# Layer-0 rows of the second network: TensorE transposes replaced by VectorE block transposes

## The chip, the cores and the metric

The kernel runs on 1 core of a Trainium2 chip. The metric is the device time in microseconds of one execution; the median of several executions is taken. The engines are TensorE (PE in the profile; PEld is its weight load, PEq, DVEq and so on an engine's sequencer), VectorE (DVE), ScalarE (ACT), GpSimd (POOL) and SyncE (SP), which here issues every DMA.

## The reference, cut to what matters

`x` is (128, 64, 384) float32, `adj` (128, 64, 64) of zeros and ones. Two small graph networks of two layers each follow one another, each with a residual and a layer norm:

```
x = layernorm(x + net0(x, adj))          # "gated" network
x = layernorm(x + net1(x, adj))          # "softmax" network, the second one
# one layer of net1, per graph of 64 nodes:
u    = h @ h.T / sqrt(384);  a = softmax(u) * adj;  attn = a / (sum(a) + 1e-10)
ctx  = (attn*upper) @ (h@wl.T + bl) + diag(attn) * (h@ws.T + bs) + (attn*lower) @ (h@wr.T + br)
h    = relu(layernorm(ctx) * g + beta)
```

Every product wants `h` with features on the partitions (`ht`). In layer 0 of net1, `h` is the output of net0 (`x1`, kept in HBM with tokens as rows), so it has to be turned. In layer 1, `h` is computed on the chip and turned from there.

## The kernel before, in words

The 8192 tokens go in 8 passes of 1024; a pass is two streams of 512 tokens (4 tiles of 128 tokens, 8 graphs). In net1 a pass has four units: units 0 and 1 are layer 0 of streams 0 and 1, units 2 and 3 are layer 1. Each matrix is split into a high part and a rest (`_hi`, `_lo`), and a product is three products of such parts. Pass 0 is written out, passes 1 to 6 are a loop on every engine, pass 7 is written out. The order of each engine's work is written by hand; semaphores tie the engines together.

One unit of net1 on TensorE (`one_pass`, L1165): `fold_parts` completes the scores of the unit (L1120, L1123); then twelve value products `values(0..11)` (L1143: 4 tiles x 3 weight matrices, 9 matmuls each), each into one of four PSUM banks; in layer 1 the exponentials are turned after value 3 (L1131). After value 8 come blocks 0 and 1 and after value 9 block 2 of `turn_block` for the next unit (L1104: 4 transposes of 128x128 each, from `x_in` when the next unit is of layer 0, from `z` when it is of layer 1). After value 11 come the next unit's scores (L105, they wait for `ht_ready`) and the four `contexts` of this unit (L1155, six matmuls each), of which number t waits for `v_lo` of tile t.

Beside it: VectorE adds the bias to each value and so frees its bank (`biased_value`, L1438), multiplies the exponentials with masks (L1450), makes the rest of `ht` (`turn_lo`, L1417) and the rest of the probabilities (L1455), adds up the diagonal (`own_probability`, L1460), and in units 3 and 0 also adds the residual of the stream that has just left layer 1 and takes its statistics (L1515, L1521 to L1530); then it reads the contexts out (`contexts_out`, L1472, L1475) and ends with `final_offset` (L1534). ScalarE takes, in this order for a unit: `exponentials` (L1220, L1226), `values_hi(0)` (L1238), `normalise` of the unit before (L1252), `values_hi(1)`, `probabilities_hi` (L1233), `values_hi(2)`, three `turn_out` for the next unit (L1201 in layer 0), `values_hi(3)`, `copy_part` (L1213). Where a stream has left layer 1 it takes `final_normalise` (L1244) before the exponentials, and that waits for L1534. GpSimd takes the rests of the values (`values_lo`, L1330, eight a unit), the diagonal (L1341), and in units 3 and 0 also gain and shift of the stream that left layer 1 (L1354, L1356, four each).

`score_ps` are two PSUM banks: a unit's scores lie there until its exponentials are done, and the next unit's scores are written at the end of the unit. `turn` are two further banks.

Net0 has its own program. Its last unit starts net1: `next_turn(0)`, `next_turn(1)` before its values, `next_turn(2)` after value 2 (L392, matmuls at L401), with `next_turn_out` on ScalarE (L461) and `next_turn_lo` on VectorE (L712), and then net1's first scores (`next_scores`, L405). While net0's last stream is finished, unit 0 of pass 0 of net1 runs already; VectorE's order for that stretch is written out from L1600.

SyncE loads `x_in` (rows of `x1`: 128 partitions x 4 tiles x 384 features), a pass ahead, and copies it within SBUF to `x_res` for the residual (L1062).

Of the kernel before, what the change touches and what calls it, by code (L numbers as in the profile page):

```python
# [14 lines left out]
P = 128  # L15
NT = 4
# [4 lines left out]
BIG = 1e30  # L21

# [28 lines left out]
class Shared:  # L51
# [3 lines left out]
    def __init__(self, nc, ctx, H, layers):  # L55
        self.H = H
        self.KO = KO = H // P
        self.HC = H + 2

        def sb(name, shape, dt=F32):  # L60
            return ctx.enter_context(nc.sbuf_tensor("b_" + name, shape, dt))

        self.const = sb("const", [P, C_ALL])

        self.w_hi = sb("w_hi", [P, layers, 3, KO, H], F32R)
        self.w_lo = sb("w_lo", [P, layers, 3, KO, H], F32R)


        self.x_in = [sb(f"x_in{s}", [P, NT, H]) for s in range(STREAMS)]
        self.a_tr = [sb(f"a_tr{s}", [P, NT, P]) for s in range(STREAMS)]  # L70
        self.ht = [sb(f"ht{s}", [P, KO, 2, TOK], F32R) for s in range(STREAMS)]
        self.z = [sb(f"z{s}", [P, NT, self.HC]) for s in range(STREAMS)]

        self.bias = sb("bias", [P, 3, layers, H])
        self.gain_f = sb("gain_f", [P, KO])
        self.shift_f = sb("shift_f", [P, KO])
        self.gain = sb("gain", [P, H])
        self.shift = sb("shift", [P, H])
# [12 lines left out]
        self.adj_loaded = [ctx.enter_context(nc.semaphore(f"b_adj_loaded{s}")) for s in range(STREAMS)]  # L91

# [17 lines left out]
def gated_layers(nc, ctx, sh, x, x_t, adj, adj_t, w_left, w_right, w_lin_t, b_lin, ln_a, ln_b, table, x1,  # L110
# [21 lines left out]
    x1_v = x1.rearrange("(i s t p) h -> i s p t h", s=STREAMS, t=NT, p=P)  # L132
    adj_v = adj.rearrange("(i s t b) r c -> i s b r t c", s=STREAMS, t=NT, b=2)
    adj_t_v = adj_t.rearrange("(i s t b) r c -> i s b r t c", s=STREAMS, t=NT, b=2)

    with ExitStack() as overlaid:
# [98 lines left out]
        def sync_program(sp):  # L235
# [35 lines left out]
            def one_pass(i, last):  # L271
                for s in range(STREAMS):

                    wait(sp, summed, i * (STREAMS * NT) + (s + 1 - STREAMS) * NT)
                    sp.dma_start(x_res[s][:], x_v[i, s]).then_inc(res_loaded[s], 16)
                    sp.wait_ge(x_split, (i * STREAMS + s + 1) * KO)
                    if not last:
                        load_x(i + 1, s)
                    else:
                        sp.wait_ge(stored[s], 16 * 2)  # L280
                        sp.dma_start(x_in[s][:], x1_v[0, s]).then_inc(sh.x_loaded[s], 16)
                for s in range(STREAMS):
# [15 lines left out]
            def next_weights(n):  # L298
                sp.dma_start(next_stage[n % 2][:], next_w[n][0].rearrange("(k p) o -> p k o", p=P))\
                    .then_inc(next_stage_in[n], 16)  # L300
# [29 lines left out]
        def tensor_program(pe):  # L330
# [62 lines left out]
            def next_turn(k):  # L393

                pe.wait_ge(sh.x_loaded[0], 16)
                if k < 2:
                    pe.wait_ge(turn_read, nth(PASSES - 1, UNITS - 1, KO, KO - 1))
                else:
                    pe.wait_ge(sh.ht_ready, k - 1)
                for t in range(NT):  # L400
                    mm = pe.transpose(turn[k % 2][:, t * P:(t + 1) * P], x_in[0][:, t, k * P:(k + 1) * P], eye)  # L401
                mm.then_inc(sh.turned, 1)

# [43 lines left out]
        def scalar_program(act):  # L447
# [4 lines left out]
            def next_weight_hi(n):  # L452
                act.wait_ge(next_stage_in[n], 16)
# [238 lines left out]
        def vector_program(dve):  # L692
# [16 lines left out]

            def next_turn_lo(k):  # L710
# [121 lines left out]
            def up_to_contexts(i, unit, last, s):  # L832
# [86 lines left out]
def softmax_layers(nc, ctx, sh, gated, x1, adj_t, w_nbr_t, table, out):  # L919
# [20 lines left out]
    x_v = x1.rearrange("(i s t p) h -> i s p t h", s=STREAMS, t=NT, p=P)  # L940
    out_v = out.rearrange("a n h -> (a n) h").rearrange("(i s t p) h -> i s p t h", s=STREAMS, t=NT, p=P)
# [4 lines left out]
    with ExitStack() as block_ctx:  # L946
# [37 lines left out]
        side_prob = (raw[1], raw[0])  # L984

# [45 lines left out]
        def _(sp):  # L1031
# [5 lines left out]
            def load_x(i, s):  # L1037
                sp.dma_start(x_in[s][:], x_v[i, s]).then_inc(x_loaded[s], 16)
# [15 lines left out]
            def one_pass(i, last):  # L1054
                for s in range(STREAMS):
                    sp.wait_ge(x_loaded[s], 16 * (i + 1))

                    wait(sp, summed, i * (STREAMS * NT) + (s + 1 - STREAMS) * NT)
                    sp.dma_start(x_res[s][:], x_in[s][:]).then_inc(x_copied[s], 16)
                    if not last:  # L1060
                        sp.wait_ge(turned, nth(i, s, KO, KO - 1))
                        sp.wait_ge(x_copied[s], 16 * (i + 1))  # L1062
# [24 lines left out]
        def _(pe):  # L1087
            gated_tensor(pe)

            def turn_block(i, unit, k):  # L1090

                layer, s = divmod(unit % UNITS, STREAMS)
                src = x_in[s] if layer == 0 else z[s]
                if layer == 0:
                    pe.wait_ge(x_loaded[s], i * 16 + 16 * (unit // UNITS + 1))
                else:
                    pe.wait_ge(z_ready, i * (STREAMS * NT) + NT * (s + 1))
# [5 lines left out]
                for t in range(NT):  # L1103
                    mm = pe.transpose(bank[:, t * P:(t + 1) * P], src[:, t, k * P:(k + 1) * P], eye)  # L1104
# [53 lines left out]
            def one_pass(i, last):  # L1158
                for unit in range(UNITS):
                    more = not (last and unit == UNITS - 1)  # L1160
                    fold_parts(i, unit)
# [6 lines left out]
                    if more:  # L1168
# [3 lines left out]
                    if more:  # L1172
# [14 lines left out]
        def _(act):  # L1187
# [7 lines left out]
            def turn_out(i, unit, k):  # L1195

                layer, s = divmod(unit % UNITS, STREAMS)
                act.wait_ge(turned, nth(i, unit, KO, k))
                bank = turn[(unit * KO + k) % 2]
                if layer == 0:  # L1200
                    nc.scalar.activation(ht_hi[s][:, k, :], bank[:], ACT.Copy).then_inc(turn_read, 1)  # L1201
                else:
# [90 lines left out]
            for t in range(3):  # L1293
                values_hi(0, 0, t)
                if t == 1:
                    weight_hi(0)
            for k in range(KO):
                turn_out(0, 1, k)
# [112 lines left out]
        def _(dve):  # L1411
            gated = gated_vector(dve)

            def turn_lo(i, unit, k):
                s = unit % STREAMS
                dve.wait_ge(turn_read, nth(i, unit, KO, k))
                nc.vector.tensor_tensor(ht_lo[s][:, k, :], turn[(unit * KO + k) % 2][:],  # L1417
                                        ht_hi[s][:, k, :].bitcast(F32), ALU.subtract).then_inc(ht_ready, 1)
# [125 lines left out]
            def up_to_contexts(i, unit, last, s):  # L1544

                more = not (last and unit == UNITS - 1)
                for j in range(3, 6):
# [66 lines left out]
            gated.gain_and_shift(3)  # L1614
            biased_value(0, 0, 5)
            biased_value(0, 0, 6)
            gated.residual_and_stats((0,))
            biased_value(0, 0, 7)
            biased_value(0, 0, 8)
            turn_lo(0, 1, 0)  # L1620
# [57 lines left out]
```

## Time and profile before

| | |
|---|---|
| median of 3 runs | 1750.47 us (1748.83 to 1750.87) |
| the profiled execution | 1750.89 us, its span 1749.1 us |
| mean granted TensorE clock | 0.993 |
| busy, share of the span | PE 97%, PEld 91%, DVE 72%, ACT 51%, POOL 47% |
| net1 in the span | from about 848 us to the end |

The profile has a page (busy time by engine, 40 slices of the span, DMA, the chain that ended last, the costliest groups of instructions) and views of the same trace: groups of instructions by line, waits, the chain in order of time, timelines of one engine, and windows. Times are from the start of the span. "Idle before" is the time in which an engine had nothing to do before an instruction, with what released it.

### The profile page before, as it was taken

To read this page: it belongs to the slowest core of one execution; us is meant where nothing else is said; L and a number is where in the kernel's file an instruction comes from. 1 tells how busy PE (TensorE), PEld (TensorE's weight loads), DVE (VectorE), ACT (ScalarE), POOL (GpSimd) and SP (SyncE) were. 2 spreads that over 40 slices of the span, in tenths; PEclk is the share of its full clock that TensorE was granted. 3 is DMA by queue.
4 is the path that set the end of the run, shared out by engine and by line. 5 is a ranking of instruction groups with operands and counts; after the bars stand their busy time and mean duration, and the time that the engine had idled before them with its cause. 6 is when DMAs were issued, how large, how long until landed. Compare 5 with 4: busy or idle time off the path is not lost.

```text
span 1749.1 us, 30427 instructions
## 1 busy us (share of the span) xinstructions
PE 1694.3 (97%) x9856; PEld 1597.7 (91%) x9856; DVE 1253.8 (72%) x2735; ACT 883.8 (51%) x1785; POOL 824.5 (47%) x860
## 2 busy tenths in 40 slices
PE   7999999999999999999999999999999999999994
PEld 6989989888988989988899999999999999999994
DVE  4587685958768586776867767677676776766766
ACT  4545455464554646455454545545445454554542
POOL 5143242424324243334556747567375664656635
PEclk9999999999999999999999999999999999999997
DMA  7014021020301202030120210202102011020200
GB/s 225 1 31 154 6 85 35 24 90 10 110 6 37 82 25 90 6 114 18 63 76 19 69 46 22 93 0 72 43 21 93 0 65 50 21 94 0 76 1 36
DMA packets 76384, 92.20 MB, mean 53 GB/s; under 512 B 29600, under 2 KB 67488, under 8 KB 76320
## 3 DMA queue, kind: packets, MB, share of 16 engines
q1 hardware_dynamic: 76320, 91.51, 15.9%
q8 instruction: 20, 0.33, 0.1%
q14 instruction: 44, 0.36, 0.1%
HBM read 53.75 MB, written 25.17 MB: 45 GB/s over the span
## 4 chain that ended last, share of the span: by engine, by line
PE 40%; issue 35%; POOL 13%; DVE 8%; ACT 3%; SPq 1%; DMA 0%; POOLq 0%; DVEq 0%; ACTq 0%
PE b_work L1143 25%; PE b_work L1155 5%; POOL g_qv_lo L621 3%; POOL b_ht L601 3%; PE b_work L355 2%; PE b_turn L1104 2%; PE b_score_ps L105 2%; DVE b_z L1515 1%; DVE b_z L1472 1%; POOL s_v_lo L1330 1%; PE b_score_ps L369 1%; PE b_work L379 1%; POOL g_keep_l L616 1%; POOL g_sigma L630 1%; POOL g_a_nat L617 1%
## 5 line engine op out<-in xcount | busy, mean ns | idle before, releaser
L1143 PE MATMUL b_work<-b_w_hi,b_ht 128*128 128x384 f32 x2304 | 615.4, 339 | 4.5 <-DVE s_v_full L1438 4.5
L1143 PEld LDWEIGHTS b_work<-b_w_hi,b_ht 128*128 128x128 f32 x2304 | 419.3, 188 | 6.5 <-DVE s_v_full L1438 6.4
L1143 PE MATMUL b_work<-b_w_lo,b_ht 128*128 128x384 f32 x1152 | 386.0, 335 | 0.0
L355 PE MATMUL b_work<-b_ht,b_w_hi 128*128 128x512 f32 x1152 | 358.3, 392 | 9.9 <-DVE b_w_lo L696 9.9
L1330 POOL TENSOR_TENSOR s_v_lo<-s_v_full,s_v_hi 128x384 fp32r<-128x384 f32 x256 | 247.0, 982 | 186.8 <-ACT s_v_hi L1238 186.0
L621 POOL TENSOR_TENSOR g_qv_lo<-g_v_full,g_qv_hi 128x384 fp32r<-128x384 f32 x128 | 132.7, 1056 | 362.0 <-ACT g_qv_hi L494 362.0
L355 PEld LDWEIGHTS b_work<-b_ht,b_w_hi 128*128 128x128 f32 x1152 | 216.5, 189 | 51.7 <-issue 9.9
L355 PE MATMUL b_work<-b_ht,b_w_lo 128*128 128x512 f32 x576 | 226.1, 393 | 0.0
L1143 PEld LDWEIGHTS b_work<-b_w_lo,b_ht 128*128 128x128 f32 x1152 | 217.3, 189 | 0.0
L719 DVE TENSOR_TENSOR g_qv_lo<-b_work,g_qv_hi 128x512 fp32r<-128x512 f32 x192 | 128.7, 686 | 112.4 <-ACT g_qv_hi L482 110.6
L379 PE MATMUL b_work<-b_w_hi,b_ht 128*128 128x384 f32 x768 | 206.6, 336 | 0.0
L1438 DVE TENSOR_TENSOR s_v_full<-b_work,b_bias 128x384 f32<-128x384 f32 x256 | 140.0, 551 | 71.2 <-PE b_work L1143 70.9
L482 ACT ACTIVATE g_qv_hi<-b_work 128x512 fp32r<-128x512 f32 x192 | 110.6, 591 | 132.4 <-PE b_work L355 132.3
L1238 ACT ACTIVATE s_v_hi<-s_v_full 128x384 fp32r<-128x384 f32 x256 | 129.4, 528 | 84.5 <-DVE s_v_full L1438 84.5
L369 PE MATMUL b_score_ps<-g_qv_hi,b_ht 128*128 128x256 f32 x768 | 146.8, 285 | 4.5 <-DVE g_qv_lo L719 4.5
L379 PEld LDWEIGHTS b_work<-b_w_hi,b_ht 128*128 128x128 f32 x768 | 139.8, 188 | 1.2
L355 PEld LDWEIGHTS b_work<-b_ht,b_w_lo 128*128 128x128 f32 x576 | 108.8, 189 | 23.3
L379 PE MATMUL b_work<-b_w_lo,b_ht 128*128 128x384 f32 x384 | 128.6, 335 | 0.0
L369 PEld LDWEIGHTS b_score_ps<-g_qv_hi,b_ht 128*128 128x128 f32 x768 | 120.5, 188 | 8.2 <-DVE g_qv_lo L719 7.0
L1438 DVE TENSOR_TENSOR s_v_own<-b_work,b_bias 128x384 f32<-128x384 f32 x128 | 71.0, 555 | 67.1 <-PE b_work L1143 67.0
L369 PE MATMUL b_score_ps<-g_qv_lo,b_ht 128*128 128x256 f32 x384 | 107.2, 279 | 0.0
L1244 ACT ACTIVATE b_z<-b_z,s_foffset,s_frstd 128x384 f32<-128x384 f32 x62 | 39.0, 699 | 134.8 <-DVE s_foffset L1534 134.8
(138 smaller groups left out, 3219.1 us busy)
## 6 DMA issues: line engine op xcount, KB each, us to landing
b_x_in<-in_x_t SPq DMA_DIRECT2D x16, 768.0 KB, 6.9
g_x_res<-in_x SPq DMA_DIRECT2D x16, 768.0 KB, 7.7
x<-b_z SPq DMA_DIRECT2D x16, 768.0 KB, 3.8
b_x_in<-x SPq DMA_DIRECT2D x16, 768.0 KB, 5.1
s_x_res<-b_x_in SPq DMA_DIRECT2D x16, 768.0 KB, 5.9
out<-b_z SPq DMA_DIRECT2D x15, 768.0 KB, 3.6
b_a_tr<-in_adj_t SPq DMA_DIRECT2D x64, 64.0 KB, 3.4
g_a_nat<-in_adj SPq DMA_DIRECT2D x32, 64.0 KB, 2.4
```

The source lines that it names most:

```text
L355: mm = pe.matmul(bank[:], w, h, start=(n == 0), stop=(n == len(pairs) - 1))
L369: mm = pe.matmul(score_ps[:, t, :, :], h, q, start=(n == 0), stop=(n == len(pairs) - 1))
L379: mm = pe.matmul(bank[:, 0:H], h, w, start=(n == 0), stop=(n == len(pairs) - 1))
L482: nc.scalar.activation(q_hi[:, m, :, d, :], work[use % RING][:], ACT.Copy).then_inc(q_hi_ready, 1)
L601: nc.gpsimd.tensor_tensor(ht_lo[s][:, k, :], xt_in[s][:, k, :], ht_hi[s][:, k, :].bitcast(F32), ALU.subtract).then_inc(x_split, 1)
L621: nc.gpsimd.tensor_tensor(v_lo[:, t, 0:H], v_full[:, t, :], v_hi[:, t, 0:H].bitcast(F32), ALU.subtract).then_inc(v_lo_ready, 1)
L719: op = nc.vector.tensor_tensor(q_lo[:, m, :, d, :], bank, q_hi[:, m, :, d, :].bitcast(F32), ALU.subtract)
L1143: mm = pe.matmul(bank[:, 0:H], h, w, start=(n == 0), stop=(n == len(pairs) - 1))
L1155: mm = pe.matmul(bank[:, 0:HC], p, v, start=(n == 0), stop=(n == len(pairs) - 1))
L1238: nc.scalar.activation(v_hi[:, t, n, 0:H], v_full[:, (2 * t + n) % VF, :], ACT.Copy)\
L1330: nc.gpsimd.tensor_tensor(v_lo[:, t, n, 0:H], v_full[:, (2 * t + n) % VF, :], v_hi[:, t, n, 0:H].bitcast(F32), ALU.subtract).then_inc(v_lo ...
L1438: nc.vector.tensor_tensor(dst, work[(unit * WN + j) % RING][:, 0:H], bias[:, side, layer, :], ALU.add).then_inc(work_free, 1)
```

## The change

The layer-0 rows of net1 are no longer turned by TensorE. `x_in` is loaded in blocks: partition 32q + t holds, for each block b of 32 tokens, the 96 features of quarter q of token 32b + t. VectorE's `transpose`, which turns each 32x32 block by itself, then gives 128 features (32 of each quarter) by 512 tokens in one instruction of 128x512. The features of `ht` thereby stand in another order, and the rows of the three layer-0 weights of net1 are loaded in the same order, by four DMAs each where there was one.

The result goes into `score_ps` (called `flipped`: two banks) once the exponentials of the unit are done. On VectorE, `flip_block` 0 and 1 stand behind values 3 and 4, and block 2 behind value 7 and `turn_lo(0)`; `turn_lo(1)` follows value 8 as before, `turn_lo(2)` value 9. On ScalarE `turn_out(0)` and `(1)` move ahead of `values_hi(2)`. `load_x` is four DMAs of 32 partitions, with runs of 384 bytes in place of 1536; `x_res` is loaded from HBM instead of being copied from `x_in`, and SyncE no longer waits for `x_loaded` and `x_copied` there. In net0's last unit the three blocks (`next_flip`) go on VectorE: 0 and 1 ahead of `mask_scores`, 2 behind `next_turn_lo(0)`; they use the `turn` banks. Layer 1's transposes from `z` stay on TensorE.

```diff
+        self.x_blocks = [b[:].rearrange("p t h -> p (t h)").rearrange("p (b f) -> p b f", b=TOK // QUAD)
+                         for b in self.x_in]
...
+def flip_rows(sh, s, k):
+
+    return sh.x_blocks[s][:, :, k * QUAD:(k + 1) * QUAD]
...
-                        sp.dma_start(x_in[s][:], x1_v[0, s]).then_inc(sh.x_loaded[s], 16)
+                        for q in range(QUADS):
+                            sp.dma_start(sh.x_blocks[s][quarter(q)], x1_b[0, s, q]).then_inc(sh.x_loaded[s], 16)
...
-                    if not more:
-                        next_turn(0)
-                        next_turn(1)
                     for t in range(1, NT):
 
                         value(i, unit, t, uses=1 if more or t < NT - 1 else 2)
-                        if not more and t == 2:
-                            next_turn(2)
...
+            def next_flip(k):
+                dve.wait_ge(sh.x_loaded[0], 16 * QUADS)
+                if k < 2:
+                    dve.wait_ge(turn_read, nth(PASSES - 1, UNITS - 1, KO, KO - 1))
+                else:
+                    dve.wait_ge(sh.ht_ready, k - 1)
+                nc.vector.transpose(turn[k % 2][:].rearrange("p (b t) -> p b t", b=TOK // QUAD), flip_rows(sh, 0, k))\
+                    .then_inc(sh.turned, 1)
...
+                if not more:
+                    next_flip(0)
+                    next_flip(1)
                 mask_scores(i, unit)
                 if not more:
                     next_turn_lo(0)
+                    next_flip(2)
...
+        flipped = [score_ps[:, 2 * b:2 * b + 2].rearrange("p t d j -> p (t d j)") for b in range(2)]
...
-                    sp.wait_ge(x_loaded[s], 16 * (i + 1))
-
                     wait(sp, summed, i * (STREAMS * NT) + (s + 1 - STREAMS) * NT)
-                    sp.dma_start(x_res[s][:], x_in[s][:]).then_inc(x_copied[s], 16)
+                    sp.dma_start(x_res[s][:], x_v[i, s]).then_inc(x_copied[s], 16)
...
+                    turn_next = more and layer_of(unit + 1) == 1
...
-                    if more:
+                    if turn_next:
                         turn_block(i, unit + 1, 0)
                         turn_block(i, unit + 1, 1)
                     values(i, unit, 9)
-                    if more:
+                    if turn_next:
                         turn_block(i, unit + 1, 2)
...
+                flip_next = more and layer_of(unit + 1) == 0
+                if flip_next:
+                    turn_out(i, unit + 1, 0)
+                    turn_out(i, unit + 1, 1)
                 values_hi(i, unit, 2)
                 if more:
-                    for k in range(KO):
+                    for k in range(2 if flip_next else 0, KO):
                         turn_out(i, unit + 1, k)
...
+            def flip_block(i, unit, k):
+
+                s = unit % STREAMS
+                dve.wait_ge(x_loaded[s], 16 * QUADS * (i + unit // UNITS + 1))
+                dve.wait_ge(sums_ready, nth(i, unit, 1, -1))
+                if k >= 2:
+                    dve.wait_ge(ht_ready, nth(i, unit, KO, k - 2))
+                nc.vector.transpose(flipped[k % 2].rearrange("p (b t) -> p b t", b=TOK // QUAD), flip_rows(sh, s, k))\
+                    .then_inc(turned, 1)
...
                 for j in range(3, 6):
                     biased_value(i, unit, j)
+                    if flip_next and j < 5:
+                        flip_block(i, unit + 1, j - 3)
                 probabilities(i, unit)
                 biased_value(i, unit, 6)
                 probabilities_lo(i, unit)
                 biased_value(i, unit, 7)
+                if flip_next:
+                    turn_lo(i, unit + 1, 0)
+                    flip_block(i, unit + 1, 2)
                 biased_value(i, unit, 8)
                 if more:
-                    turn_lo(i, unit + 1, 0)
+                    turn_lo(i, unit + 1, 1 if flip_next else 0)
+                if turn_next:
                     turn_lo(i, unit + 1, 1)
                 biased_value(i, unit, 9)
```

In the written-out stretch of pass 0 the three blocks stand behind gain and shift of tile 3, behind value 5, and behind value 7 with `turn_lo(0, 1, 0)`.

## Rows read from the trace of the kernel before

**Rows 1.** Page, busy time by engine: us, share of the span, instructions.

```profile
PE 1694.3 (97%) x9856; PEld 1597.7 (91%) x9856; DVE 1253.8 (72%) x2735; ACT 883.8 (51%) x1785; POOL 824.5 (47%) x860
```

**Rows 2.** Chain that ended last, 1040 to 1110 us: start, length, line.

```profile
1058.18 0.87 PE b_turn L1104 x8
1060.62 0.44 PE b_turn L1104 x4
...
1089.22 0.07 DVE s_v_full L1438
...
1101.77 2.09 issue
```

**Rows 3.** Waits: engine line <- releaser: us, times, longest (first PE's in net1).

```profile
PE b_work L1155 <- POOL s_v_lo L1330: 5.5, 7, 0.8
PE b_work L1143 <- DVE s_v_full L1438: 4.5, 6, 0.9
...
DVE s_total L1481 <- issue: 11.2, 5, 2.4
```

**Rows 4.** Groups by line and form: busy us, mean ns, idle before.

```profile
L1104 PE MATMUL b_turn<-b_const,b_x_in 128*128 128x128 f32 x180 | 24.6, 273 | 2.0 <-DVE b_ht L1417 2.0
L1417 DVE TENSOR_TENSOR b_ht<-b_turn,b_ht 128x512 fp32r<-128x512 f32 x93 | 62.9, 689 | 52.8 <-ACT b_turn L1204 38.5 <-ACT b_ht L1201 14.2
L1515 DVE SCALAR_TENSOR_TENSOR b_z<-b_z,s_x_res 128x384 f32<-128x384 f32 x64 | 50.4, 828 | 0.0
```

**Rows 5.** Timeline of VectorE in a unit 3: start, length, idle before.

```profile
1051.97 0.56 DVE L1438 TENSOR_TENSOR s_v_full<-b_work,b_bias 128x384 f32<-128x384 f32 x1 [1.45 <-PE b_work L1143]
1053.54 0.56 DVE L1438 TENSOR_TENSOR s_v_own<-b_work,b_bias 128x384 f32<-128x384 f32 x1 [1.01 <-PE b_work L1143]
...
1056.87 0.54 DVE L1438 TENSOR_TENSOR s_v_full<-b_work,b_bias 128x384 f32<-128x384 f32 x1
1058.22 0.56 DVE L1438 TENSOR_TENSOR s_v_own<-b_work,b_bias 128x384 f32<-128x384 f32 x1 [0.81 <-PE b_work L1143]
1059.29 1.29 DVE L1417 TENSOR_TENSOR b_ht<-b_turn,b_ht 128x512 fp32r<-128x512 f32 x2 [0.51 <-ACT b_ht L1201]
1060.75 0.56 DVE L1438 TENSOR_TENSOR s_v_full<-b_work,b_bias 128x384 f32<-128x384 f32 x1 [0.17 <-PE b_work L1143]
...
1062.75 0.56 DVE L1438 TENSOR_TENSOR s_v_full<-b_work,b_bias 128x384 f32<-128x384 f32 x1 [0.33 <-PE b_work L1143]
```

**Rows 6.** Timeline of ScalarE, end of that unit 3 into unit 0.

```profile
1073.96 2.51 ACT L1244 ACTIVATE b_z<-b_z,s_foffset,s_frstd 128x384 f32<-128x384 f32 x4 [7.54 <-DVE s_foffset L1534]
```

**Rows 7.** Timeline of GpSimd in unit 0.

```profile
1078.61 1.85 POOL L1330 TENSOR_TENSOR s_v_lo<-s_v_full,s_v_hi 128x384 fp32r<-128x384 f32 x2 [2.91 <-ACT s_v_hi L1238]
...
1091.53 4.59 POOL L1330 TENSOR_TENSOR s_v_lo<-s_v_full,s_v_hi 128x384 fp32r<-128x384 f32 x4
```

**Rows 8.** Timeline of PE, end of that unit 0 into unit 1.

```profile
1091.92 0.34 PE L1155 MATMUL b_work<-s_v_hi,s_prob_hi 128*128 128x386 f32 x1
...
1096.25 0.44 PE L1155 MATMUL b_work<-s_v_hi,s_prob_hi 128*128 128x386 f32 x1 [0.78 <-POOL s_v_lo L1330]
...
1104.17 0.34 PE L1143 MATMUL b_work<-b_w_hi,b_ht 128*128 128x384 f32 x1
1105.27 0.44 PE L1143 MATMUL b_work<-b_w_hi,b_ht 128*128 128x384 f32 x1 [0.76 <-DVE s_v_full L1438]
```

**Rows 9.** Timeline of PE, net0's last unit and pass 0 of net1.

```profile
844.68 1.70 PE L105 MATMUL b_score_ps<-b_ht 128*128 128x256 f32 x12 [0.41 <-DVE b_ht L712]
...
868.61 0.76 PE L1104 MATMUL b_turn<-b_const,b_x_in 128*128 128x128 f32 x4 [2.04 <-DVE b_ht L1417]
```

**Rows 10.** Windows: stretch, busy by engine, PEclk, DMA share, GB/s.

```profile
869.00:872.40 3.40, 3.40 (x14) 3.40 (x13) 2.95 (x5) 1.01 (x2) 3.40 (x4) 0.50 0.60 173
872.40:875.00 2.60, 2.60 (x20) 2.60 (x19) 2.56 (x5) 0.53 (x1) 2.60 (x3) 0.99 0.01 3
```

**Rows 11.** DMA issues: out<-in, queue, count, KB each, median us to landing.

```profile
b_x_in<-x SPq DMA_DIRECT2D x16, 768.0 KB, 5.1
```

More of the change, by code:

```diff
@@ L21 @@
 BIG = 1e30
+QUAD = 32
+QUADS = P // QUAD
 C_EYE, C_LE, C_GT, C_LT = 0, 128, 256, 384
@@ L91, in __init__, with quarter @@
         self.adj_loaded = [ctx.enter_context(nc.semaphore(f"b_adj_loaded{s}")) for s in range(STREAMS)]
+def quarter(q):
+    return slice(q * QUAD, (q + 1) * QUAD)
+def flip_rows(sh, s, k):
+    return sh.x_blocks[s][:, :, k * QUAD:(k + 1) * QUAD]
 def three_products(H_hi, H_lo, W_hi, W_lo):
@@ L132, in gated_layers @@
     x1_v = x1.rearrange("(i s t p) h -> i s p t h", s=STREAMS, t=NT, p=P)
+    x1_b = x1.rearrange("(i s b t) (q f) -> i s q t b f", s=STREAMS, b=TOK // QUAD, t=QUAD, q=QUADS)
     adj_v = adj.rearrange("(i s t b) r c -> i s b r t c", s=STREAMS, t=NT, b=2)
@@ L298, in next_weights @@
             def next_weights(n):
-                sp.dma_start(next_stage[n % 2][:], next_w[n][0].rearrange("(k p) o -> p k o", p=P))\
-                    .then_inc(next_stage_in[n], 16)
+                rows = next_w[n][0].rearrange("(q k p) o -> q p k o", q=QUADS, k=KO)
+                for q in range(QUADS):
+                    sp.dma_start(next_stage[n % 2][quarter(q)], rows[q]).then_inc(next_stage_in[n], 16)
             def next_adj(s):
@@ L391, in contexts @@
                     mm.then_inc(work_full, 1)
[L393 to L402, printed above, removed]
             def next_scores():
@@ L452, in next_weight_hi @@
             def next_weight_hi(n):
-                act.wait_ge(next_stage_in[n], 16)
+                act.wait_ge(next_stage_in[n], 16 * QUADS)
                 last_use = value_use(1, NT - 1) if n == 2 else query_use(1, QB - 1)
@@ L940, in softmax_layers @@
     x_v = x1.rearrange("(i s t p) h -> i s p t h", s=STREAMS, t=NT, p=P)
+    x_b = x1.rearrange("(i s b t) (q f) -> i s q t b f", s=STREAMS, b=TOK // QUAD, t=QUAD, q=QUADS)
     out_v = out.rearrange("a n h -> (a n) h").rearrange("(i s t p) h -> i s p t h", s=STREAMS, t=NT, p=P)
@@ L1037, in load_x @@
             def load_x(i, s):
-                sp.dma_start(x_in[s][:], x_v[i, s]).then_inc(x_loaded[s], 16)
+                for q in range(QUADS):
+                    sp.dma_start(sh.x_blocks[s][quarter(q)], x_b[i, s, q]).then_inc(x_loaded[s], 16)
             def load_adj(i, s):
@@ L1055, in one_pass @@
                 for s in range(STREAMS):
-                    sp.wait_ge(x_loaded[s], 16 * (i + 1))
                     wait(sp, summed, i * (STREAMS * NT) + (s + 1 - STREAMS) * NT)
-                    sp.dma_start(x_res[s][:], x_in[s][:]).then_inc(x_copied[s], 16)
+                    sp.dma_start(x_res[s][:], x_v[i, s]).then_inc(x_copied[s], 16)
                     if not last:
                         sp.wait_ge(turned, nth(i, s, KO, KO - 1))
-                        sp.wait_ge(x_copied[s], 16 * (i + 1))
                         load_x(i + 1, s)
@@ L1090, in turn_block @@
             def turn_block(i, unit, k):
[L1092 to L1097, printed above, removed]
+                s = unit % STREAMS
+                pe.wait_ge(z_ready, i * (STREAMS * NT) + NT * (s + 1))
                 if k < 2:
@@ L1103, in turn_block @@
                 for t in range(NT):
-                    mm = pe.transpose(bank[:, t * P:(t + 1) * P], src[:, t, k * P:(k + 1) * P], eye)
+                    mm = pe.transpose(bank[:, t * P:(t + 1) * P], z[s][:, t, k * P:(k + 1) * P], eye)
                 mm.then_inc(turned, 1)
@@ L1198, in turn_out @@
                 act.wait_ge(turned, nth(i, unit, KO, k))
+                if layer == 0:
+                    nc.scalar.activation(ht_hi[s][:, k, :], flipped[k % 2], ACT.Copy).then_inc(turn_read, 1)
+                    return
                 bank = turn[(unit * KO + k) % 2]
-                if layer == 0:
-                    nc.scalar.activation(ht_hi[s][:, k, :], bank[:], ACT.Copy).then_inc(turn_read, 1)
-                else:
+                if layer == 1:
                     for out_ in (ht_hi[s][:, k, :], bank[:]):
@@ L1292, in _ @@
             gated_normalise(0)
[L1293 to L1298, printed above, removed]
+            values_hi(0, 0, 0)
+            values_hi(0, 0, 1)
+            weight_hi(0)
+            turn_out(0, 1, 0)
+            turn_out(0, 1, 1)
+            values_hi(0, 0, 2)
+            turn_out(0, 1, 2)
             values_hi(0, 0, 3)
@@ L1415, in turn_lo @@
                 s = unit % STREAMS
+                full = flipped[k % 2] if layer_of(unit) == 0 else turn[(unit * KO + k) % 2][:]
                 dve.wait_ge(turn_read, nth(i, unit, KO, k))
-                nc.vector.tensor_tensor(ht_lo[s][:, k, :], turn[(unit * KO + k) % 2][:],
-                                        ht_hi[s][:, k, :].bitcast(F32), ALU.subtract).then_inc(ht_ready, 1)
+                nc.vector.tensor_tensor(ht_lo[s][:, k, :], full, ht_hi[s][:, k, :].bitcast(F32),
+                                        ALU.subtract).then_inc(ht_ready, 1)
+            def flip_block(i, unit, k):
+                s = unit % STREAMS
+                dve.wait_ge(x_loaded[s], 16 * QUADS * (i + unit // UNITS + 1))
[4 more added lines that the diff above has]
+                    .then_inc(turned, 1)
             def maximum(i, unit):
@@ L1546, in up_to_contexts @@
                 more = not (last and unit == UNITS - 1)
+                flip_next = more and layer_of(unit + 1) == 0
+                turn_next = more and layer_of(unit + 1) == 1
                 for j in range(3, 6):
                     biased_value(i, unit, j)
+                    if flip_next and j < 5:
+                        flip_block(i, unit + 1, j - 3)
                 probabilities(i, unit)
@@ L1614, in _ @@
             gated.gain_and_shift(3)
+            flip_block(0, 1, 0)
             biased_value(0, 0, 5)
+            flip_block(0, 1, 1)
             biased_value(0, 0, 6)
@@ L1618, in _ @@
             biased_value(0, 0, 7)
+            turn_lo(0, 1, 0)
+            flip_block(0, 1, 2)
             biased_value(0, 0, 8)
-            turn_lo(0, 1, 0)
             turn_lo(0, 1, 1)
```

## Prediction

> **What bounds the kernel now.** I read the busy time by engine first: TensorE is busy for 97% of the span, VectorE for 72%, GpSimd for 47% [rows 1]. So nearly every microsecond taken from TensorE's queue should come back, unless another chain ends just behind it. The chain that ended last shows one such chain. In a loop pass it runs along TensorE through the four pieces of layer-0 transposes (those of a unit 3 are shown, a unit 0 has the same two lengths), leaves TensorE at value 10 of unit 0 and goes through VectorE's work up to `final_offset`, then 2.09 us of "issue" before the first instruction of the next turn of the loop [rows 2]. That gap comes five times, once for each back edge of a loop of six turns [rows 3]. TensorE then waits 0.76 us for the bias of value 0 of unit 1 [rows 8].
>
> TensorE's waits in net1 show two kinds. Seven times (once a pass from pass 1 on) the last context of unit 0 waits 0.78 us for `v_lo`, 5.5 us together; six times a value waits for the bias, 4.5 us together, 0.75 on the mean [rows 3], five of them at the back edges. The first kind is the warning: GpSimd is 47% busy on the whole, but in unit 0 it works without a gap from 1078.61 (first `v_lo`, released by ScalarE) to 1096.12, where its last four `v_lo` end [rows 7], and TensorE's last context starts at 1096.25 [rows 8]. There GpSimd, not TensorE, is the bound already.
>
> **What goes from TensorE.** A unit loses 12 transposes: 0.87 + 0.44 = 1.31 us in the chain [rows 2]. VectorE's starts say the same from the other side: values 4 and 5 are 1.57 apart, values 8, 9 and 10 are 2.53 and 2.00 apart, so 4.53 - 3.14 = 1.39 us go with them [rows 5]. I use 1.35. The group counts 180 transposes, 15 units [rows 4]: seven units 3, seven units 0 of passes 1 to 7, and unit 0 of pass 0. If all of it came back, that were 15 x 1.35 = 20.3 us.
>
> **What VectorE gets, and the price of a flip.** The trace has no block transpose. The nearest row is `turn_lo`, one instruction of the same 128x512 with one operand in PSUM: 0.69 us, and two in a row take 1.29 [rows 4, 5], so 0.60 of queue. Below, it can hardly undercut the bias of 384 elements, 0.56 [rows 5]; above, if the array of 32x32 had to be filled and emptied in turn, or float32 went in several passes, it were two or three times the row, 1.4 to 2.1. I take 0.69, 0.60 in a row, because it moves as many elements a lane. VectorE: DVE Perf Modes (the Trainium skill), section "The three transpose paths", gives 311 ns for 128x128 in bf16; four of them, as an estimate, are 1.24 us a flip. By that price the sum below would be the same within a microsecond, since the cover is longer than that.
>
> The cover, in the unit 3 shown [rows 5]: flip 0 stands behind value 3, in front of 1.45 us of idle time; flip 1 behind value 4, in front of 1.01. Both hide. Value 7 is done at 57.4 (leaving out the 1000), then `turn_lo(0)` to 58.0, flip 2 to 58.6, value 8 to 59.1 (0.4 late; its bank is wanted only by the contexts, behind the scores), `turn_lo(1)` to 59.7, value 9 when it is due, 58.22 + 1.57 = 59.8, `turn_lo(2)` to 60.9, and value 10 when due, at 61.4 instead of 62.75. `ht` is ready at 60.9, TensorE asks for it at 61.4 + 1.57 = 62.9, the end of value 11. So VectorE meets value 10 1.35 us earlier with 0.5 us to spare. This holds up to flips of about 1.2 us; at 1.75 value 10 would come no earlier than before, and each further 0.1 us costs 0.3 a unit, since three flips stand in the row.
>
> **Where the saving of unit 3 goes.** Everything from value 10 of unit 3 to the end of VectorE's work is one row of instructions without a gap; `final_offset` releases ScalarE's `final_normalise` at 1073.96 after 7.54 us of idleness [rows 6], then come the exponentials, the first `values_hi`, and GpSimd's 17.5 us without a gap [rows 7]. All of that moves 1.35 earlier with value 10, and so does the end of unit 0.
>
> **Where the saving of unit 0 goes.** TensorE saves 1.35 again and reaches the contexts 2.7 earlier, but the last `v_lo` is only 1.35 earlier: 1094.8. The first context would start at 1091.92 - 2.7 = 1089.2 [rows 8]. So the 0.78 us of waiting become 0.78 + 1.35 = 2.1, and in two pieces of about 1.1 us, before context 2 and before context 3, since each needs two `v_lo` and these are 4.59 / 4 = 1.15 us apart [rows 7]. Unit 0's own saving is given back. `turn_out` ahead of `values_hi(2)` costs nothing: GpSimd comes to those `v_lo` last in its order.
>
> **The back edge.** VectorE's chain from value 10 of unit 0 does move by the full 2.7 us, TensorE by 1.35 at that place. So the bias of value 0 comes 1.35 earlier against TensorE than before, and the wait of 0.76 us goes: 5 x 0.75 = 3.8 us over the five edges [rows 3, 8]. Next late there is TensorE itself.
>
> **The start of net1.** In net0's last unit three flips (1.8 us) enter VectorE ahead of the last rest of `ht`, for which the scores wait 0.41 already [rows 9]. TensorE saves its 1.35 there and waits 0.41 + 1.35 + 1.7 = 3.4 us: a loss of about 1.7. In pass 0's unit 0 the wait of 2.04 us before block 2 goes [rows 9], with the 1.35, but VectorE there is full with the end of net0 and gets three flips more; I take 1.7 us won for 1.7 lost, zero together, with -3 and +3 as ends.
>
> **TensorE's clock.** After that wait of 2.04 us a stretch of 3.4 us ran at a granted clock of 0.50, the 1.2 GHz level; behind the waits of 0.76 and 0.78 it stayed at 1.0. The stretch cost 3.40 - 14 x 0.13 = 1.6 us (14 matmuls in it, 20 in the 2.60 us behind it) [rows 9, 10]. The new waits of about 1.1 + 1.1 us with one context between lie between the two cases, in seven passes, and the 3.4 us in front of net1's first scores lie above. I take one stretch beyond the one that is there now: +1.6; ends 0 and 8 x 1.6 = 12.8.
>
> **DMA.** `x_in` in runs of 384 bytes instead of 1536 may take some times 5.1 us [rows 11]; it is issued when the turned rows are read and wanted a pass later, over 80 us. `x_res` from HBM has the same room. SyncE's four issues for one, and the loss of two waits, are behind nothing that anybody waits for. Zero.
>
> **Sum.** 7 x 1.35 = 9.5, plus 3.8, less 1.6: 11.7 us. The profiled execution took 1750.89, the median of the runs is 1750.47; so 1739.
>
> **Rivals.**
> 1. All of it comes back: GpSimd's row in unit 0 turns out shorter. For it: its `v_lo` vary, 1.15 us in this place against 1.85 / 2 = 0.93 for the first pair [rows 7], and VectorE's residual (L1515, two operands in SBUF, 0.83 us [rows 4]) runs beside them and would move. Against: it has to get 1.4 us shorter in seven passes. Then 20.3 + 3.8 - 1.6 = 22.5 gives 1728. Chance 0.1.
> 2. The flips hold GpSimd up. They read SBUF, and flip 2 of unit 0 falls into GpSimd's gapless row: 7 x 0.6 = 4.2 us less, 1743. SBUF — State Buffer (the Trainium skill), section "SBUF: two separate sides", has VectorE take the port pair that it shares with GpSimd only for two SBUF inputs or a two-port mode; by that rule, with one SBUF input and PSUM as output, the flips cost GpSimd nothing. Chance 0.1.
> 3. The clock falls at every one of the eight waits: 1739 + 11.2 = 1750, no change. For it: the two waits are together as long as the one of 2.04. Against: two pieces, with matmuls between. Chance 0.1.
> 4. Slower: the flip is a slow instruction. From 1.75 us on, the chain through value 10 of unit 3 gets longer; at 2.1 (three times the row) it is 3 x 0.35 = 1.05 us a pass, 7.4 us, and the start of net1 pays 3 x 1.5 = 4.5 more: 1763. For it: nothing here shows its rate. Against: as many elements as `turn_lo`, with one operand less. Chance 0.08.
> 5. The transposes go but the chain does not follow (VectorE's extra work makes value 10 late by 1.35): only the five edges remain, 1747. Chance 0.07.
>
> **Numbers.** The forecast, 1733 to 1744, has 0.55. A change of less than 0.2% (3.5 us) can't be told from none with this kernel. Faster: forecast, rivals 1 and 2, some of 5, 0.80. Same: rival 3 and most of 5, 0.11. Slower: rival 4 and the upper end of 3, 0.09. For eight times in ten the range runs from 1728 to 1749: it takes in rivals 1, 2 and 5 and part of 3.
>
> **What would show it.** Transposes from `x_in` gone from the groups (180 to 0), a VectorE group of 48 with 0.6 to 0.7 us each. TensorE's wait for `v_lo` grows from 5.5 to about 16 us over seven passes, the wait for the bias at the back edges is gone. Value 10 follows value 8 by 3.1 instead of 4.5 us. The passes are 2.1 us shorter. It is wrong if TensorE's waits for `v_lo` don't grow (rival 1), if flips last over 1.2 us, or if the granted clock has more than two stretches of 0.5 in net1.

## The result, and the profile after

The changed kernel takes 1746.44 us (median of 20 runs, 1743.19 to 1749.03) against 1749.93 for the kernel before (20 runs, 1748.47 to 1750.99): ratio 0.9981, interval 0.9974 to 0.9988. It is faster, by 3.5 us, where 11.7 had been forecast, and above the forecast's range of 1733 to 1744. The profiled execution of the changed kernel took 1744.34 us, span 1742.2; that of before took 1750.89.

The first row is the busy time by engine of the page after, against [rows 1]; the others are TensorE's waits after, against [rows 3] (us in total, times, longest).

```profile
PE 1676.6 (96%) x9664; PEld 1581.4 (91%) x9664; DVE 1286.0 (74%) x2783; ACT 884.4 (51%) x1785; POOL 824.6 (47%) x860
```

```profile
PE b_work L1165 <- POOL s_v_lo L1347: 15.8, 15, 1.8
...
PE b_score_ps L119 <- DVE b_ht L722: 3.6, 1, 3.6
PE b_work L1153 <- DVE b_z L1500: 1.7, 6, 0.3
```

TensorE has 192 instructions less: 180 of the second network, 12 of the tail of the first. Its wait for `v_lo` has grown from 5.5 to 15.8 us, as foreseen. The wait for the bias at the back edges is gone; in its place a wait of 0.3 us for a context's bank, six times.

The groups by line and form, after: the flips and the residual (busy us, mean ns of one, idle time before), against [rows 4].

```profile
L1543 DVE SCALAR_TENSOR_TENSOR b_z<-b_z,s_x_res 128x384 f32<-128x384 f32 x64 | 57.5, 939 | 0.0
...
L1445 DVE STREAM_TRANSPOSE b_score_ps<-b_x_in 128x512 f32<-128x512 f32 x45 | 32.3, 718 | 9.4 <-ACT s_expo L1238 7.4
```

A flip costs 0.72 us. The residual, which the change doesn't touch, has gone from 0.828 to 0.939 us.

The windows after, around the two waits of unit 0 in four passes, the first of them one in which the clock held; the number behind the POOL column is the granted clock, against [rows 10].

```profile
1092.00:1095.00 3.00, 2.31 (x11) 2.00 (x12) 2.85 (x11) 0.00 (x0) 2.90 (x5) 1.00 0.00 0
...
1310.70:1314.10 3.40, 3.40 (x14) 3.40 (x14) 3.30 (x7) 0.00 (x0) 3.40 (x4) 0.50 0.00 0
...
1419.90:1423.30 3.40, 3.32 (x13) 3.33 (x13) 3.30 (x7) 0.00 (x0) 3.36 (x3) 0.51 0.00 0
...
1529.20:1532.60 3.40, 2.98 (x11) 2.99 (x12) 3.23 (x8) 0.00 (x0) 3.30 (x4) 0.50 0.00 0
```

TensorE's timeline at the second of these places, the first with a fall (start, length, idle time before):

```profile
1308.45 0.44 PE L1165 MATMUL b_work<-s_v_hi,s_prob_hi 128*128 128x386 f32 x1 [1.76 <-POOL s_v_lo L1347]
...
1310.24 0.44 PE L1165 MATMUL b_work<-s_v_hi,s_prob_hi 128*128 128x386 f32 x1 [0.48 <-POOL s_v_lo L1347]
...
1311.62 0.52 PE L1165 MATMUL b_work<-s_v_hi,s_prob_lo 128*128 128x386 f32 x1
```

In three of the seven passes the clock falls to the 1.2 GHz level right behind the two waits; in the other four it stays at 1.0. The first wait is 1.75 or 1.76 us in the three and 1.66 to 1.74 in the four, the second 0.46 to 0.48 in all seven. A fourth stretch lies at the start of net1, from 846.5; the last 18 to 20 us of the kernel run at the lower level before and after. From pass 1 on, from one last context of unit 0 to the next, a pass after takes 108.10 or 108.12 us without a stretch and 109.42 to 109.74 with one; before it took 109.73 to 109.99, and 108.81 in the one period without a back edge.

The 20 runs of the changed kernel differ in the same way: the mean granted clock is 0.990 or 0.991 in the seven shortest (up to 1745.47 us) and 0.988 or 0.989 in the thirteen others.

The last difference is at the end of unit 3. VectorE and GpSimd after:

```profile
1059.94 0.56 DVE L1466 TENSOR_TENSOR s_v_full<-b_work,b_bias 128x384 f32<-128x384 f32 x1 [0.41 <-PE b_work L1153]
1060.41 0.67 DVE L1488 TENSOR_REDUCE s_own<-s_expo 128x4 f32<-128x512 f32 x1
1061.00 2.46 DVE L1543 SCALAR_TENSOR_TENSOR b_z<-b_z,s_x_res 128x384 f32<-128x384 f32 x2
```

```profile
1059.10 3.95 POOL L1347 TENSOR_TENSOR s_v_lo<-s_v_full,s_v_hi 128x384 fp32r<-128x384 f32 x4
...
1076.57 1.86 POOL L1347 TENSOR_TENSOR s_v_lo<-s_v_full,s_v_hi 128x384 fp32r<-128x384 f32 x2 [2.91 <-ACT s_v_hi L1250]
...
1089.64 4.24 POOL L1347 TENSOR_TENSOR s_v_lo<-s_v_full,s_v_hi 128x384 fp32r<-128x384 f32 x4
```

The same place before, VectorE and then GpSimd:

```profile
1063.82 1.69 DVE L1515 SCALAR_TENSOR_TENSOR b_z<-b_z,s_x_res 128x384 f32<-128x384 f32 x2
```

```profile
1060.56 2.81 POOL L1330 TENSOR_TENSOR s_v_lo<-s_v_full,s_v_hi 128x384 fp32r<-128x384 f32 x3
1063.95 1.14 POOL L1330 TENSOR_TENSOR s_v_lo<-s_v_full,s_v_hi 128x384 fp32r<-128x384 f32 x1 [0.57 <-ACT s_v_hi L1238]
```

Before, the first two residuals had one `v_lo` of 1.14 us beside them and took 1.69 us. After, they begin earlier and lie beside GpSimd's `v_lo` for 2.05 us (1061.00 to 1063.05): 2.46 us. The next two, with GpSimd idle, take 1.01 in both traces. So the saving of value 10 loses 0.77 us on its way to `final_offset`.

The same residuals after, one by one, and the last two `v_lo` beside them:

```profile
1061.00 1.31 DVE L1543 SCALAR_TENSOR_TENSOR b_z<-b_z,s_x_res 128x384 f32<-128x384 f32 x1
1062.24 1.22 DVE L1543 SCALAR_TENSOR_TENSOR b_z<-b_z,s_x_res 128x384 f32<-128x384 f32 x1
```

```profile
1060.89 1.01 POOL L1347 TENSOR_TENSOR s_v_lo<-s_v_full,s_v_hi 128x384 fp32r<-128x384 f32 x1
1061.86 1.18 POOL L1347 TENSOR_TENSOR s_v_lo<-s_v_full,s_v_hi 128x384 fp32r<-128x384 f32 x1
```

Each residual ends 0.41 to 0.42 us behind the end of the `v_lo` that was running when it began. This holds for all 44 residuals of the trace that begin while a GpSimd instruction has more than 0.15 us left; the 18 with GpSimd idle take 0.54 to 0.55 us. Before, the first of the pair began 0.13 us ahead of its `v_lo` (1063.82 against 1063.95) and took 0.55; only the second had to wait. So the 0.77 us are one more wait of a residual for a `v_lo`.

### The profile page after: what moved, and what is told of

It reads as the page before. It is cut to its first block, busy times and chain, and to the rows that moved or that the text cites. A ratio compares the mean times of both kernels' runs of the same rounds, so it can differ in the third digit from the quotient of the medians.

```text
span 1742.2 us, 30190 instructions
## 1 busy us (share of the span) xinstructions
PE 1676.6 (96%) x9664; PEld 1581.4 (91%) x9664; DVE 1286.0 (74%) x2783; ACT 884.4 (51%) x1785; POOL 824.6 (47%) x860
## 4 chain that ended last, share of the span: by engine, by line
issue 46%; POOL 27%; PE 19%; DVE 5%; ACT 2%; SPq 1%; POOLq 1%; DMA 0%; DVEq 0%; ACTq 0%
PE b_work L1153 11%; POOL s_v_lo L1347 8%; POOL g_qv_lo L622 3%; POOL b_ht L602 3%; POOL b_z L1371 3%; PE b_work L372 2%; POOL b_z L1373 2%; PE b_work L1165 2%; POOL s_expo L1358 1%; POOL s_keep L1341 1%; POOL s_rstd L1362 1%; PE b_score_ps L386 1%; PE b_work L396 1%; POOL g_keep_l L617 1%; POOL g_sigma L631 1%
## 5 line engine op out<-in xcount | busy, mean ns | idle before, releaser
L1153 PE MATMUL b_work<-b_w_hi,b_ht 128*128 128x384 f32 x2304 | 605.4, 337 | 2.4 <-DVE b_z L1500 1.7
L396 PE MATMUL b_work<-b_w_hi,b_ht 128*128 128x384 f32 x768 | 206.2, 336 | 0.0
```

What stands on the lines that cost most here:

```text
L396: mm = pe.matmul(bank[:, 0:H], h, w, start=(n == 0), stop=(n == len(pairs) - 1))
L1153: mm = pe.matmul(bank[:, 0:H], h, w, start=(n == 0), stop=(n == len(pairs) - 1))
```

## The experiments

All ratios are against runs of the kernel before on the same chip. Two causes were on trial: the clock behind unit 0's waits, and the row of GpSimd that sets the end of unit 0 and slows the residuals. One experiment, x2_unit3, which was to keep the flips in unit 3 alone and have TensorE turn the rows of stream 1 in unit 0, gave no time, so what the flips of unit 0 are worth by themselves is not shown.

**x1_fill: the wait filled with matmuls.** Eight matmuls whose product nobody reads go in front of context 2 of unit 0.

```diff
                 for t in range(NT):
+                    if unit == 0 and t == 2:
+                        for _ in range(8):
+                            pe.matmul(turn[1][:, 0:HC], prob_hi[0][:, 0, :], v_hi[:, 0, 0, :], start=True, stop=True)
                     pe.wait_ge(v_lo_ready, nth(i, unit, 2 * NT, 2 * t + 1))
```

> The changed kernel with eight more matmuls (8 x 0.18 = 1.4 us, their result is not read) on TensorE ahead of context 2 of every unit 0, inside the wait for v_lo of 1.75 us that the changed kernel has there. Theory A, the clock: the granted clock falls to 0.50 behind these waits in some passes (three of seven in the profiled run, 3.41 us each, 1.6 us lost each; more in the slower runs), and this took the rest of the forecast gain. Then the stretches of 0.50 in passes 1 to 7 go, and the time is 1738 to 1741, with the runs within 2 to 3 us of each other instead of 6. Theory B, GpSimd and VectorE took it by themselves: no difference from the changed kernel, 1745 to 1748.

Measured: 1741.13 us (5 runs, 1740.47 to 1741.76), ratio 0.9949 (0.9936 to 0.9963). TensorE does more and the kernel is 5.3 us faster than the changed one: theory A, 0.1 us above its range. Two windows of x1_fill, at the same place of two passes, and the wait:

```profile
1310.00:1313.40 3.40, 2.94 (x17) 2.62 (x18) 3.23 (x12) 0.00 (x0) 3.30 (x4) 1.00 0.00 0
1414.70:1418.10 3.40, 3.02 (x18) 2.71 (x16) 3.40 (x7) 0.24 (x1) 3.40 (x4) 1.00 0.00 0
```

```profile
PE b_work L1168 <- POOL s_v_lo L1350: 5.8, 14, 0.5
```

From pass 1 on every pass now takes 108.05 to 108.11 us, the granted clock stays at 1.0 in all seven, and of the four stretches only the one at the start of net1 is left. The runs lie within 1.3 us where those of the changed kernel lie within 5.8. In pass 0 the filler sits where TensorE waited 0.41 us at most, and it costs 1.5 us (the last context of the first unit 0 of the loop at 987.42 instead of 985.92), so without stretches in the loop the change would stand, by estimate, at 1741.13 - 1.5 = 1739.6. The median of the changed kernel lost 1746.44 - 1739.6 = 6.8 us to the clock, four stretches at 1.6 by estimate; its profiled execution 4.7, three stretches; the periods above give 4.5 for these three.

**x3_diag0 and x4_diag30: GpSimd's row made shorter.** The diagonal of the probabilities goes from GpSimd (1.3 us of its row) to VectorE (0.68 us), in x3_diag0 for the units 0 of passes 1 to 7, in x4_diag30 for the units 3 of all passes too. The diff is that of x4_diag30; x3_diag0 has `(4,)`.

```diff
-                        diagonal(i, unit + 1)
+                        if unit + 1 not in (3, 4):
+                            diagonal(i, unit + 1)
...
+                if unit in (3, 4):
+                    dve.wait_ge(sums_ready, nth(i, unit, 1, 0))
+                    nc.vector.tensor_tensor(expo[:], raw[0], keep[s][2][:], ALU.mult).then_inc(diag_ready, 1)
                 for n in range(2):
                     nc.vector.tensor_tensor(side_prob[n], raw[0], keep[s][n][:], ALU.mult).then_inc(prob_ready, 1)
```

> The changed kernel with the diagonal of unit 0 (passes 1 to 7) taken by VectorE from the exponentials in PSUM ahead of the probabilities (about 0.6 us there) instead of by GpSimd (1.3 us). Theory, GpSimd's row in unit 0 sets its end: that row is 1.25 us shorter, TensorE's waits for v_lo fall from 2.2 to about 1 us a pass, the clock holds in passes 1 to 7, and the time is 1746.4 - 7 x 1.25 - 4 or 5 x 1.6 = 1730 to 1733. Rival, another chain (the end of unit 3 on VectorE, or the loop edge) sets it: 1743 to 1747.

Measured: 1731.56 us (4 runs, 1731.17 to 1732.29), ratio 0.9895 (0.9879 to 0.991). TensorE's wait in x3_diag0:

```profile
PE b_work L1165 <- POOL s_v_lo L1347: 7.6, 15, 0.8
```

The two waits of unit 0 shrink from 1.7 and 0.5 us to 0.26 and 0.78, and no pass has a stretch at half clock. Of the 1.3 us that GpSimd no longer spends, 1.16 come back in each pass (106.94 us), seven times 1.15 from the 1739.6 above to 1731.56, inside the theory's range: its row is what ends last in unit 0.

> As x3_diag0, and the diagonal of unit 3 goes to VectorE too. Theory, contention: in the changed kernel the first two residuals of unit 3 took 2.46 us beside GpSimd's four v_lo, 1.69 before the change, and this lost 0.77 of the 1.35 us of a pass. With GpSimd 1.25 us earlier there they take 1.7 to 2.0, against 0.6 us more on VectorE, of which 0.4 is hidden: 1728 to 1731, 1 to 3 us below x3_diag0. Rival, no contention, the residuals take as long as before: the 0.2 us that is not hidden shows, 0 to 2 us above x3_diag0.

Measured: 1727.30 us (4 runs, 1727.07 to 1727.42), ratio 0.9871 (0.9856 to 0.9886), 4.3 us better than x3_diag0 and below the range of either expectation. VectorE and GpSimd of x4_diag30 at the end of the unit 3 shown above:

```profile
1059.87 1.68 DVE L1547 SCALAR_TENSOR_TENSOR b_z<-b_z,s_x_res 128x384 f32<-128x384 f32 x2
```

```profile
1058.93 2.20 POOL L1347 TENSOR_TENSOR s_v_lo<-s_v_full,s_v_hi 128x384 fp32r<-128x384 f32 x2 [0.45 <-ACT s_v_hi L1250]
```

GpSimd is done with `v_lo` at 1061.13 instead of 1063.05, the pair of residuals is back at 1.68 us, the mean of the residual at 0.815. The first residual takes 0.54 us again, as before the change, since the `v_lo` that it meets at 1059.87 has 0.08 us left; in x3_diag0 it took 1.31. Passes take 106.18 us, 0.76 less than in x3_diag0 (106.94), close to the 0.77 that the pair had lost. So the second cause is real too, and it was the smaller.

**x5_before30: the same move without the flips.** The edit of x4_diag30 in the kernel before.

> The kernel before, without any flip, but with the diagonals of units 3 and 0 of passes 1 to 7 computed by VectorE instead of GpSimd, as in x4_diag30. It tells how much of the 22 us of x4_diag30 belongs to the flips. Theory (GpSimd's row in unit 0 swallowed the saving of the flips): here the row only removes the wait for v_lo that the kernel before has, 7 x 0.78 = 5.5 us, so 1744 to 1745, TensorE keeps its wait of about 0.75 at five back edges, and the flips are then worth 1744.5 - 1727.3 = 17 us once GpSimd is out of the way. Rival (the moved diagonals are worth the 20 us by themselves, and the flips add the same 3.5 us as without them): 1731.

Measured: 1753.20 us (10 runs, 1751.67 to 1753.57) against 1749.27, ratio 1.0017 (1.0007 to 1.0026). Both expectations missed: alone, the move makes the kernel a little slower. The waits of TensorE in x5_before30:

```profile
PE b_work L1143 <- DVE b_z L1476: 8.0, 7, 1.2
...
PE b_work L1143 <- DVE s_v_full L1439: 6.2, 6, 1.3
```

The wait for `v_lo` is gone as expected, but VectorE's chain takes its place: 1.14 us on the mean for the bank of a context in each of seven passes, and the wait at the back edges grows from 0.75 to 1.03 on the mean. VectorE in unit 0, before and then in x5_before30, and GpSimd there in x5_before30:

```profile
1090.29 1.69 DVE L1515 SCALAR_TENSOR_TENSOR b_z<-b_z,s_x_res 128x384 f32<-128x384 f32 x2
```

```profile
1090.35 2.17 DVE L1519 SCALAR_TENSOR_TENSOR b_z<-b_z,s_x_res 128x384 f32<-128x384 f32 x2
```

```profile
1089.94 4.59 POOL L1330 TENSOR_TENSOR s_v_lo<-s_v_full,s_v_hi 128x384 fp32r<-128x384 f32 x4
```

GpSimd's row ends earlier, but its four `v_lo` now lie beside both pairs of residuals. The first residual begins 0.41 us behind a `v_lo` and has to wait for it, where before it began ahead of GpSimd's instruction; the first pair takes 0.48 us longer, and VectorE, which no flip has put ahead, is late by that. So three chains end within about a microsecond of one another in unit 0 of the kernel before: TensorE's queue, GpSimd's row and VectorE's. The flips take from TensorE and bring VectorE's value 10 forward, the diagonals take from GpSimd. The flips are worth 3.5 us alone and 1753.2 - 1727.3 = 26 us with the diagonals moved; the diagonals cost 3 to 4 us alone and give 19 with the flips. I had expected 17 for the flips, because I had left VectorE's chain out.

**x6_tail: the flips of net1's first unit ahead.** On top of x4_diag30 the three flips of net1's first unit go into net0's last queries.

```diff
+                            if tail and j == QB - 1:
+                                next_flip(0)
+                                next_flip(1)
                             query_lo(i, unit + 1, j)
...
                             gain_and_shift(i, s, 2)
+                            if tail:
+                                next_turn_lo(0)
+                                next_flip(2)
                             gain_and_shift(i, s, 3)
+                            if tail:
+                                next_turn_lo(1)
+                                next_turn_lo(2)
...
-                    next_flip(0)
-                    next_flip(1)
                 mask_scores(i, unit)
```

> x4_diag30, and at net0's end the three flips of net1's first unit, with the rests of ht, go ahead of the residuals: flips 0 and 1 into the 1.35 us that VectorE idles in front of the last query's rest, the third flip and the rests between the last two gains and shifts. Theory (the wait of 3.65 us in front of net1's first scores and the half-clock stretches behind it are the price of the order in which VectorE reaches the flips): the scores then wait under 1 us, at most one stretch at 0.50 at the start of net1, 1727.3 - 3 - 1.6 = about 1722.5, range 1720 to 1724.5. Rival (VectorE is full there with the end of net0, so what is taken from the front comes back as a wait in pass 0's unit 0, as the prediction had for the kernel after): 1726 to 1728.

Measured: 1726.24 us (4 runs, 1725.80 to 1726.57), ratio 0.9865 (0.9849 to 0.9882): 1.1 us better than x4_diag30, and 0.5 between the two profiled executions, where the theory had 5 and the rival nearly nothing. Waits of TensorE in x6_tail:

```profile
PE b_work L1153 <- DVE s_v_own L1467: 1.2, 1, 1.2
PE b_score_ps L119 <- DVE b_ht L1436: 1.2, 1, 1.2
PE b_work L407 <- DVE g_prob_lo L749: 1.1, 1, 1.1
PE b_work L1153 <- DVE s_v_full L1467: 0.6, 1, 0.6
```

The wait of 3.65 us in front of net1's first scores is gone, and no stretch at half clock is left at the start of net1 (x4_diag30 had two, from 845.0 to 851.8). But the scores of net1's next unit start at 872.57 instead of 872.94: the rival was right. VectorE works there with hardly a gap, TensorE waits for it in four small pieces instead of one, and to be rid of the 6.8 us of half clock and of the long wait brought 0.4 us at this place. That fits VectorE, and not TensorE, being the one that ends last there; that the same stretch costs 1.6 us in a unit 0 and next to nothing here is argued from these rows, not tried by itself.

## Why the prediction was wrong, step by step

- **The clock's term failed: it was too small.** I took one half-clock stretch more than before and named more than two in net1 as what would show me wrong. The profiled execution has four (the kernel's last microseconds, slow in both kernels, not counted), its passes lost 4.5 us to three of them where I had 1.6, and the median lost 6.8. This is rival 3 in part, held at 0.1. I had weighed the two pieces against one wait of 2.04 us that was followed by a fall and single waits of 0.78 that were not, and settled on the value next to zero. The case lay in between in fact: the clock falls in some passes and not in others. With x1_fill, which has the work between the waits and nothing else, the kernel stands at 1741.13, and at an estimated 1739.6 without the filler's own price. The sum had 13.3 us without the clock, where the medians give 1749.93 - 1739.6 = 10.3 and the two profiled executions 11.0. The 2 to 3 us that are missing belong to the next step.
- **"One row of instructions without a gap, all of that moves 1.35 earlier" was too large.** Value 10 does move (1059.94 after, 1062.75 before, less the 1.5 us that the pass has gained by then: 1.3), but the residuals behind it get 0.77 us longer beside GpSimd, one more wait for a `v_lo`, and ScalarE's `final_normalise` starts only 0.53 earlier within the pass (1071.91 against [rows 6], less 1.52). By the periods without a half-clock stretch (108.11), the one pass without a back edge is shorter by 0.71 us instead of 1.35 (the 0.53, and GpSimd's row 0.2 shorter), and the five others (109.87 on the mean before) by 1.76 instead of 2.1. x4_diag30, which clears that place, gets the pair back to 1.68. I had named the residual as something that would move beside GpSimd, but only as a chance for GpSimd's row to get shorter; in the row of VectorE I kept its old length. The term 7 x 1.35 = 9.5 measured 0.71 in the one such period and, from pass 0 to pass 1, 1.08: about 5.3 us in all, if the seven are alike.
- **The price of a flip was right**: 0.718 us against 0.69, and flips hide in unit 3 as worked out. Only the remark that a dearer flip would change the sum by less than a microsecond leaves out the start of net1, where three flips stand in front of a wait: at twice the 0.60 us of queue they would have cost 3 x 0.6 = 1.8 us more there.
- **Unit 0 was right.** Its saving is given back to GpSimd: the wait for `v_lo` is 15.8 us (about 16 foreseen). Of its two pieces the sum of 2.2 was right and the split was not, 1.75 and 0.47 instead of 1.1 and 1.1. GpSimd's row has 17.3 us, 17.5 before [rows 7]; x3_diag0 shows by taking 1.3 us out that it sets the end.
- **The back edge came out partly by luck.** The wait of 0.75 is gone, five times, but a pass with an edge gains 1.05 beyond one without, 5.3 us instead of 3.8, which hides part of what the step above lost. Part of it is not the reason given: the gap of 2.2 us on VectorE vanished with the change as well (below). By the starts, the bias of value 0 comes 2.1 us ahead of TensorE after, where the forecast had it 0.6 ahead (1.35 - 0.76); with that gap it would have come just when TensorE asks for it, by estimate. How much of the 1.05 belongs to the flips is not tested.
- **The start of net1**: TensorE waits 3.64 us in front of the scores (3.4 foreseen), and the start as a whole gains 0.43 us up to the last context of pass 0's unit 0 (zero foreseen). x6_tail shows why that wait is nearly free.
- **DMA was right**: nobody waits for the transfers, though packets rose from 76384 to 107991.
- Rival 2 (flips hold up GpSimd) has nothing for it: GpSimd's row didn't get longer, and the first two `v_lo` of unit 0, with flips beside them, took 1.86 us against 1.85 [rows 7]. What does meet GpSimd is VectorE's residual, with two inputs in SBUF: in the rows above it ends 0.41 to 0.42 us behind the `v_lo` that was running. This agrees with SBUF — State Buffer (the Trainium skill), section "SBUF: two separate sides", by which such an operation shares a port pair with GpSimd as an exclusive lock: the one that starts first has it for its whole instruction, and the other is blocked.

The sum in the profiled execution: 11.0 us won up to the last unit 0 (6.58 measured between the two traces there, and 4.5 that the three stretches took), where 13.3 had been worked out without the clock. They are 0.4 from the start of net1, 1.1 from pass 0 to 1, 0.7 from pass 1 to 2, and five times 1.76: VectorE's row cost 9.5 - 5.3 = 4.2 us, more than the 2.2 that are missing, and the back edges (1.5 over the forecast) and the start (0.4) gave part of it back.

## What to carry to other kernels

Where work is taken from the busiest engine and a wait opens in its place, price the clock on that wait as a part of the forecast, by the nearest rows on both sides, and not as a rest: here 6.8 of some 10 us of gain hung on it, and eight useless matmuls brought back 5.3. When the chain in front of the wait belongs to another engine, shorten that one in the same change; two edits that each do little or harm alone can be worth 22 us together, so list every chain that ends near the same point before an edit is dropped. And when an instruction is moved in time, ask what it will lie beside: its length in the old trace holds only for the old neighbours, and 0.1 us can decide which of the two has to wait.

## What the runs showed of the hardware

- Behind two waits (1.66 to 1.76 and 0.46 to 0.48 us, work of a context between them) the clock fell to the 1.2 GHz level in three passes of one execution and not in the four others. The three have the longest first waits, but by 0.01 us at the border; what decides it among passes so alike stays open. Behind waits of 0.29 to 0.38 and 0.46 to 0.48 us (x1_fill) it held in all seven passes.
- A residual of VectorE (two inputs in SBUF) took 0.54 to 0.55 us with GpSimd idle. One that began while a GpSimd instruction still had more than 0.15 us to run ended 0.41 to 0.42 us after that instruction, in all 44 such cases after and all 36 in x5_before30. GpSimd pays as well: in the units shown, a `v_lo` that began while a residual was under way took 1.14 to 1.34 us, the others 0.86 to 1.03.
- The gap of 2.09 to 2.4 us that VectorE had as "issue" in front of the first instruction of a loop turn [rows 2, 3] isn't in the changed kernel, and a queue for instructions moved 19 packets instead of 44. x5_before30, with one VectorE instruction more and no flips, has the gap (11.4 us, five times) and the 44 packets; all kernels with the flips have neither. The cause wasn't tried.
